# Two chained cross-attention layers: middle stage, second attention and last stage in one block, first attention written out

### What does this kernel compute?

```python
# layer 0: 16 heads of 16, key mask, then an MLP
x = layer_norm(hidden, ln1_w, ln1_b)
q, k, v = x @ q_w + q_b, ctx @ k_w + k_b, ctx @ v_w + v_b
attn = softmax(where(mask, q k^T / 4, min))
hidden = (attn v) @ cproj_w + cproj_b + residual
y = gelu_tanh(layer_norm(hidden, ln2_w, ln2_b) @ fc_w + fc_b)      # 256 -> 1024
hidden = hidden + y @ proj_w + proj_b
# layer 1: 32 query heads of 8 on 8 key heads, additive mask
q, k, v = hidden @ Wq + bq, ctx @ Wk + bk, ctx @ Wv + bv
attn = softmax(q k^T / sqrt(8) + mask)                             # mask [56, 1500] per batch
out = (attn v) @ Wo + bo + hidden
return (out - mean) * rsqrt(var + eps) * gamma + beta
```

### What was edited?

`middle`, `attention1` and `last` are replaced by one block, `fused1`. Its work is cut into pairs of batches (112 tokens). The middle stage of pairs 0 and 1 runs before the first unit of attention; that of pair p+2 runs in chosen slots of the attention of pair p, and the last stage of pair p-1 too. All of it uses the one PSUM bank `pj`. The sums of the second attention stay in SBUF (`ot_pair`), and so do the rows between the layers (`out`, four buffers); the split queries still go through DRAM. The GELU is written with Tanh on ScalarE and four VectorE operations per half, and the square roots are replaced by Newton steps on VectorE. Both attentions are written out for all passes, with constants in every wait, and in the second one the extra `nop` after waits is gone.

```diff
 # attention0
         def iterations(eng, body):
-            body(-1)
-            body(0)
-            with eng.Fori(1, NI - 2) as i:
+            for i in range(-1, NI):
                 body(i)
-            body(NI - 2)
-            body(NI - 1)
...
-def attention1(nc, q_stack, ctx_t, amask, wk, bk, wv, ones_d, eye_d, i2_d, ident_d, o_t):
+def fused1(nc, d):
...
+    MID = {"sums": 1, "o_t": 4, "cproj": 9, "y_t": 13, "fc0": 18, "fc1": 20, "proj": 24, "x_t": 27, "q": 29}
+    MID_FIRST = {"sums": 1, "o_t": 2, "cproj": 3, "y_t": 5, "fc0": 6, "fc1": 8, "proj": 12, "x_t": 14, "q": 15}
+    LAST = {"sums": 5, "o_t": 8, "oproj": 15}
...
+        def middles(p, stage, at):
+            if p < 0:
+                return tuple(m for m in range(2) if MID_FIRST[stage] + 15 * m == at)
+            return (p + 2,) if MID[stage] == at and p + 2 < PAIRS else ()
+        def slots():
+            for b in range(-2, B):
+                for k in range(16):
+                    yield b, 4 * b + k // 4, k % 4, b // 2, 16 * (b % 2) + k
...
+            def normalize_rows(dst, src, st, ag, rs, eps, signal):
+                step(nc.vector.bn_stats(st[0:S], src[0:S]))
+                dve.wait_ge(s_dv, steps[0])
+                step(nc.vector.bn_aggr(ag[0:S], st[0:S]))
...
+                for three in (3.0, 12.0, 768.0):
+                    step(nc.vector.scalar_tensor_tensor(out=square[0:S], in0=rs[0:S], scalar=rs[0:S, 0:1], in1=scaled[0:S],
+                                                        op0=ALU.mult, op1=ALU.mult))
+                    dve.wait_ge(s_dv, steps[0])
+                    step(nc.vector.scalar_tensor_tensor(out=rs[0:S], in0=square[0:S], scalar=-three, in1=rs[0:S],
+                                                        op0=ALU.add, op1=ALU.mult))
+                    dve.wait_ge(s_dv, steps[0])
...
+            def hidden(p):
+                dve.wait_ge(s_cp, p + 1)
+                dve.wait_ge(s_xb, p + 1)
+                nc.vector.tensor_tensor(hid[0:S], pj[0:S, 0:D], x_b[p % 2][0:S], ALU.add).then_inc(s_hid, 1)
+                dve.wait_ge(s_hid, p + 1)
+                normalize_rows(y_n, hid, stats, aggr, rstd, L0.eps, s_yn)
...
+            for b, w, ss, p, at in slots():          # VectorE
+                t = 4 * w + ss + LEAD
+                if unit_in(t // NSS):
+                    reduce_pair(t // NSS, t % NSS)
+                    if t % NSS == 3:
+                        split_max(t // NSS)
+                for m in middles(p, "sums", at - 1):
+                    dve.wait_ge(s_sum, m + 1)
+                    divide(o_n, inv, L0.heads, L0.hd, s_on)
+                for m in middles(p, "cproj", at - 1):
+                    hidden(m)
...
+            def project_columns(src, weight, first, count):
+                for j in range(count):
+                    for kt in range(KT):
+                        mm = nc.tensor.matmul(pj[:, j * S:(j + 1) * S], weight[:, kt, (first + j) * 128:(first + j + 1) * 128],
+                                              src[:, kt, :], start=(kt == 0), stop=(kt == KT - 1))
...
+            def middle_fc(p, h):
+                bank_free()
+                pe.wait_ge(s_yt, 2 * p + 2)
+                project_columns(y_t, wf, 4 * h, 4).then_inc(s_fc, 1)
+                read_by(s_fx, 4 * (2 * p + h + 1))
...
+            for b, w, ss, p, at in slots():          # TensorE
+                t = 4 * w + ss + LEAD
+                if unit_in(t // NSS):
+                    max_scores(t // NSS, t % NSS)
+                if unit_in(w):
+                    for j in range(3):
+                        exp_scores(w, 3 * ss + j)
...
+                for m in middles(p, "sums", at):
+                    middle_sums(m)
+                for m in middles(p, "o_t", at):
+                    middle_o_t(m)
...
+                for m in lasts(p, "oproj", at):
+                    last_oproj(m)
+                if ss == 3 and unit_in(w + 1):
+                    transpose_max(w + 1)
```

More of the change, by code:

```diff
@@ L1121, in attention1 @@
     HK = ly.hk
+    PAIRS = B // 2
+    S = SUB
+    MF = INNER // 128
     PROD = slice(64, 112)
@@ L1130, in sb, with two @@
             return ctx.enter_context(nc.sbuf_tensor("a1_" + name, shape, dt))
+        def two(name, shape, dt=F32):
+            return [sb(f"{name}{i}", shape, dt) for i in range(2)]
         def pb(name, shape):
@@ L1139, in attention1 @@
         stack_q = [sb(f"stack_q{i}", [128, HU, 64], BF16) for i in range(4)]
[L1140 to L1143, removed]
+        stack_m = two("stack_m", [128, LKP], BF16)
+        mask_f = two("mask_f", [128, LK])
+        mask_p2 = two("mask_p2_", [128, LK], BF16)
+        split_rest = sb("split_rest", [128, LK])
         i2 = sb("i2", [128, COLS], BF16)
[L1145 to L1149, removed]
+        ctxt = two("ctxt", [128, KT, LK])
+        kv32 = two("kv32_", [128, LKP])
+        k_parts = two("k_parts", [64, 3, LK], BF16)
+        v_sb = two("v_sb", [128, NKT, ly.kv, VW])
         probs = [sb(f"probs{i}", [128, COLS]) for i in range(NP)]
-        ot_sb = [sb(f"ot_sb{i}", [128, 2, LQ]) for i in range(2)]
+        ot_pair = two("ot_pair", [128, 2 * UB, S])
         w_sb = sb("w_sb", [128, KT, 2, ly.kvd])
@@ L1231, in _ @@
                 sp.dma_start(dst, src).then_inc(s_weights, 16)
+            for p in range(2):
+                load_middle(p)
+            load_mask(0, 0)
             for s in range(4):
[L1233 to L1235 removed]
+                sp.dma_start(stack_q[s][3:3 + LQ, :, 0:LQ], d["eye"].rearrange("p (h q) -> p h q", h=HU)
+                             ).then_inc(s_rows, 16)
             load_ctx(1, 1)
@@ L1238, in _ @@
             sp.wait_ge(s_init, MEMSETS)
[L1239 to L1255, removed]
+            sp.wait_ge(s_rows, 16 * 12)
+            for b in range(-2, B):
+                p = b // 2
+                for u in range(UB):
+                    w = UB * b + u
+                    if u == 0 and b % 2 == 0 and p >= 0 and p + 1 < PAIRS:
+                        store_queries(p + 1)
+                    if u == 0 and batch_in(b + 3) and b + 3 >= 2:
+                        wait(sp, s_kd, NCH * (b + 2))
+                        load_ctx(b + 3, (b + 3) % 2)
+                    if b == -2 and u == 3:
+                        store_queries(0)
+                    if unit_in(w + 4):
+                        load_stack(w + 4)
+                    if u == 2 and batch_in(b + 2) and b + 2 >= 2:
+                        sp.wait_ge(s_mxd, SLOTS * UB * (b + 1))
+                        load_mask(b + 2, b % 2)
+                    if u == 1 and b % 2 == 1 and p + 3 < PAIRS and p + 3 >= 2:
+                        sp.wait_ge(s_sum, p + 2)
+                        sp.wait_ge(s_xb, p + 2)
+                        load_middle(p + 3)
+                    if u == 3 and b % 2 == 1 and p >= 1:
+                        store_out(p - 1)
+            store_out(PAIRS - 1)
+            for x in range(2):
+                sp.wait_ge(s_outst[x], 16 * (PAIRS // 2))
         @block.gpsimd
@@ L1294, in split_keys @@
[L1294 to L1303, removed]
+                pool.wait_ge(s_kp, 4 * n + 1)
+                nc.gpsimd.tensor_tensor(rest, src, parts[:, 0], ALU.subtract).then_inc(s_kp, 1)
+                pool.wait_ge(s_kp, 4 * n + 2)
@@ new lines, in bias_out, with scale_y @@
+            def bias_out(p):
+                pool.wait_ge(s_x1, p + 1)
+                wait(pool, s_h1, p - 1)
+                nc.gpsimd.tensor_tensor(out_b[p % 2][0:S], out[p % 4][0:S], bo[0:S], ALU.add).then_inc(s_outb, 1)
+            def scale_y(p):
+                y = y1[p % 2][0:S]
+                pool.wait_ge(s_y1, p + 1)
+                nc.gpsimd.tensor_tensor(y, y, ga[0:S], ALU.mult).then_inc(s_yf, 1)
+                pool.wait_ge(s_yf, 2 * p + 1)
+                nc.gpsimd.tensor_tensor(y, y, be[0:S], ALU.add).then_inc(s_yf, 1)
+                pool.wait_ge(s_yf, 2 * p + 2)
@@ new lines, in _ @@
+            pool.wait_ge(s_mid_w, 16 * len(mid_weights))
+            for p in range(2):
+                bias_x(p)
+            for b in range(-2, B):
+                p = b // 2
+                if b % 2 == 0 and p >= 1:
+                    bias_out(p - 1)
+                if batch_in(b + 1):
+                    split_mask(b + 1)
+                if b % 2 == 0 and p >= 0 and p + 2 < PAIRS:
+                    bias_x(p + 2)
+                if b % 2 == 1 and p >= 1:
+                    scale_y(p - 1)
+                if batch_in(b + 2):
+                    split_keys(b + 2)
@@ new lines, in bias_fc, with tanh @@
+            def bias_fc(p, h):
+                act.wait_ge(s_fc, 2 * p + h + 1)
+                for j in range(4):
+                    nc.scalar.activation(fx[h][:, j, :], pj[:, j * S:(j + 1) * S], ACT.Identity,
+                                         bias=bf[:, 4 * h + j:4 * h + j + 1]).then_inc(s_fx, 1)
+            def tanh(p, h):
+                act.wait_ge(s_fw, 2 * (2 * p + h) + 2)
```

(214 more changed lines are left out.)

752 lines of the change are left out of this document (262 added, 490 removed).

### What did one profiled run look like?

One profiled execution on the slowest core, in us unless ns is written; L12 is line 12 of the kernel. 1 busy time (PEld: TensorE's weight loads), 2 busy tenths in 40 slices (PEclk: granted clock), 3 DMA queues, 4 the chain that ended last, 5 costly groups with the idle time before them and its releaser, 6 DMA issues. The chain is left out here.

```text
span 3612.2 us, 112747 instructions
## 1 busy us (share of the span) xinstructions
PE 3257.2 (90%) x43360; PEld 1963.7 (54%) x43360; DVE 2021.0 (56%) x4800; ACT 1454.4 (40%) x3126; POOL 1403.1 (39%) x1106
## 2 busy tenths in 40 slices
PE   2899989898989999968579999999999999999977
PEld 1465656555655566646335555555555555555546
DVE  4444434343434444424257777676767767777745
ACT  0233333333333333410035555555555555555540
POOL 0654545353544455300054444443434344444400
PEclk7999999998999999978879999999999999999996
DMA  5676656566656666531234433343333334333332
GB/s 133 150 166 152 159 130 158 135 152 146 153 131 161 142 168 150 113 96 41 72 109 107 108 94 99 102 109 87 100 108 96 99 96 109 92 100 105 74 80 84
DMA packets 309869, 421.41 MB, mean 117 GB/s; under 512 B 177160, under 2 KB 212616, under 8 KB 309320
## 3 DMA queue, kind: packets, MB, share of 16 engines
q1 hardware_dynamic: 249944, 396.77, 44.5%
q10 hardware_dynamic: 59376, 17.11, 2.3%
HBM read 159.22 MB, written 25.69 MB: 51 GB/s over the span
## 5 line engine op out<-in xcount | busy, mean ns | idle before, releaser
L1402 DVE CUSTOM_DVE_ANT_0 a_mx<-a_mx,a_mask_f 128x500 f32<-128x500 f32 x1536 | 1001.1, 709 | 451.1 <-PE a_mx L1424 444.9
L1350 ACT ACTIVATE a_probs<-a_ex 128x448 f32<-128x448 f32 x1536 | 726.7, 545 | 641.6 <-PE a_ex L1441 641.3
L988 DVE TENSOR_REDUCE a_neg_max<-a_mx 128x1 f32<-128x1500 f32 x256 | 440.5, 1721 | 675.0 <-PE a_mx L1012 675.0
L1441 PE MATMUL a_ex<-a_stack_q,a_stack_k 112*128 112x224 bf16 x3072 | 553.0, 261 | 0.0
L1438 PE MATMUL a_ex<-a_i,a_stack_m 120*128 120x448 bf16 x1536 | 552.6, 360 | 0.3 <-ACT a_stack_q L1358 0.3
L936 ACT ACTIVATE a_probs<-a_ex 128x448 f32<-128x448 f32 x768 | 363.2, 548 | 438.4 <-PE a_ex L1024 437.8
L1424 PE MATMUL a_mx<-a_stack_k,a_stack_q 48*128 48x500 bf16 x1536 | 431.0, 380 | 46.2 <-DVE a_pair_max L1402 17.8
L1078 PE MATMUL a_pj<-a_ctxt,a_w_sb 128*128 128x512 f32 (+1 forms) x768 | 374.9, 611 | 60.4 <-DVE a_identb L957 38.6
L1064 PE MATMUL a_pj<-a_w_sb,a_ctxt 128*128 128x256 f32 (+1 forms) x1536 | 404.4, 408 | 18.8 <-issue 10.0
L1463 PE MATMUL a_pv<-a_probs,a_v_sb 128*9 128x112 f32 x12288 | 403.4, 261 | 0.0
L1441 PEld LDWEIGHTS a_ex<-a_stack_q,a_stack_k 112*128 112x128 bf16 x3072 | 304.1, 99 | 147.4 <-issue 5.8
(11 more groups left out here) (138 smaller groups left out, 3634.6 us busy)
## 6 DMA issues: line engine op xcount, KB each, us to landing
a_stack_k<-a_k_parts SPq DMA_DIRECT2D x384, 375.0 KB
a_ctxt<-in_ctx_t SPq DMA_DIRECT2D x64, 1500.0 KB, 7.0
a_stack_k<-a_mask_p SPq DMA_DIRECT2D x128, 328.1 KB
a_stack_k<-a_k_parts SPq DMA_DIRECT2D x768, 46.9 KB
a_mask_f<-in_amask SPq DMA_DIRECT2D x64, 328.1 KB
o_t<-a_ot_sb ACTq DMA_DIRECT2D x192, 56.0 KB, 2.3
l_ot<-o_t SPq DMA_DIRECT2D x4, 1792.0 KB, 9.4
a_kmask<-in_kmask SPq DMA_DIRECT2D x32, 187.5 KB, 6.4
```

The costliest lines, as they stand in the source:

```text
L988: nc.vector.tensor_reduce(neg_max[w % 2][:, pair:pair + 1], mx[:, :, 0:CH], AX.XY, ALU.max, negate=True).then_inc(s_mxd, 1)
L1350: nc.scalar.activation(probs[(3 * ss + j) % NP][:], ex[j][:, 0:COLS], ACT.Exp).then_inc(s_exp, 1)
L1402: nc.vector.tensor_tensor_reduce(out=mx[c][:, 0:CH], in0=mx[c][:, 0:CH], in1=mask_f[x][:, c * CH:(c + 1) * CH], scale=1.0, scalar=-3.40282 ...
L1441: mm = nc.tensor.matmul(bank[:, g * 4 * LQ:(g + 1) * 4 * LQ], stack_k[s][0:ROWS_EXP, g, keys], stack_q[s][0:ROWS_EXP, 4 * g:4 * g + 4, 0:L ...
```

### How fast was the old version?

| what | before |
|---|---|
| median time of three runs | 3604.39 us (3602.02 to 3611.12) |
| the profiled execution, its own time | 3614.1 us |
| its span in the trace | 3612.2 us |
| PE busy | 3257.2 us (90%) |
| DVE / ACT / POOL busy | 2021.0 / 1454.4 / 1403.1 us |
| last matmul of the first attention | about 1543 us |
| first and last matmul of the middle stage | 1566.4 and about 1769 us |
| first matmul of the second attention | 1804.5 us |
| last stage | about 3503 us to the end |

### Did it help?

New time over old: 1.0037, so close to no change.

The changed kernel takes 3615.44 us (median of 20 runs, 3606.21 to 3638.03) against 3604.25 us for the kernel before in the same comparison (20 runs). The ratio is 1.0037, with a 95% interval from 1.0021 to 1.0052: slower by about a third of a per cent. The forecast was 3455 us.

The account below looks back on a forecast made before the run. TensorE was taken to bound both attentions, busy 46 to 50 us of every 50 us window. 3604 - 70 - 40 - 175 - 85 + 185 + 40 = 3459, say 3455 us, range 3365 to 3545 us.

Parts of the forecast that it names:

- TensorE waiting for late maxima: Second attention: VectorE's norm chain, some 5 us twice a pair, comes between maxima reductions; adds 40 us of TensorE waiting.
- Loops written out: Both attentions: written-out passes run matmuls faster than looped ones; 70 us gone in the first, 40 us in the second.
- The stretch between the attentions: From 1543 to 1850 us, 307 us until TensorE fills its window again; an estimated 130 us stays, 175 us go.
- The last stage: Behind the second attention: takes 109 us; one pair's chain of some 20 us remains, 85 us go.
- TensorE work moved into the second attention: Middle and last stage work at full clock plus extra weight loads, less the pairs outside: about 185 us added on TensorE.
- the way to the other side: VectorE limits the second attention, each pair losing 18 us rather than 2.5 to late maxima: about 3700 us; slower 0.05.
- the price: Second attention: each pair of batches loses 2.5 us to late maxima, within the 40 us added for TensorE waiting.

### Why was the prediction wrong?

The kernel was forecast at 3455 us (3365 to 3545) and took 3615 us. The terms outside the second attention came within 15 us; inside it one was far off, the one for TensorE waiting for late maxima.

- **Loops written out.** Expected: 70 us in the first attention and 40 us in the second, from the matmuls per window inside and outside the hardware loop. (The prediction opened with TensorE busy 46 to 50 us of every 50; its own row at the end of a pass, 650 to 700 us, has 40.09. Nothing in the sum rests on that sentence.) Measured: the first attention ends 60 us earlier (1483 us instead of 1544 us). With the loops written out and nothing fused the kernel took 3537 us, 67 us less, of which the second attention gave 21 us. There 40 us was twice too much.
- **The stretch between the attentions.** Expected 175 us less; 306 us became 117 us, 189 us less.
- **The last stage.** Expected 85 us less; the 110 us behind the last attention matmul became 13 us, 97 us less.
- **TensorE work moved into the second attention.** Expected 185 us. TensorE's time there less idle time and less half of the time at half clock rose from 1596 to 1771 us, by 175 us. The term was sized well.
- **TensorE waiting for late maxima: the step that failed.** I expected 40 us, from the plain length of the norm's chain on VectorE, some 5 us twice a pair of batches, and nothing for the clock. TensorE's idle time in the stretch rose by 64 us (32 to 96), and its time at 1.2 GHz from 45 to 266 us, which costs up to another 111 us. So this term was 175 us, and that is after the 21 us that writing out the passes saves in the same stretch; without them it is nearer 195 us, an estimate. Late maxima had been named as the way to the other side, with 18 us a pair; measured it is (64 + 111) / 16 = 11 us a pair. The stretch up to the last attention matmul became 360 us longer instead of the 185 us that the terms for it came to (185 + 40 - 40), and 60 + 189 + 97 = 346 us of gain elsewhere don't cover that.

What I had not put into the term is where the lateness comes from. The middle and last stages bring VectorE some 20 operations a pair with two inputs in SBUF (Newton steps, GELU, query splits). When GpSimd is in one of its 1.4 to 3.3 us passes over 1500 columns, such an operation ends only with GpSimd's: one number per partition took 2.88 us instead of 0.22. The maxima behind it in VectorE's queue are then late, and with three PSUM banks `mx` for the scores TensorE can go on for one slot only (three of the matmuls that the maxima are taken from, and what goes with them), 2.7 us at full clock. The waits then bring TensorE down to half clock, in pieces of mostly 7 to 14 us.

That VectorE's small operations are held by GpSimd's long ones is the main cause of the missing gain, and it was isolated on the chip. With GpSimd's splits shortened to 32 columns from batch 6 on (which leaves out a part of the computation) and every other instruction kept, the changed kernel took 3484 us, 132 us less, while the same shortening in the kernel before won only 21 us. The waits for maxima fell from 95 to 37 us and the half-clock time from 266 to 93 us.

The rest is smaller. With short splits in both kernels the change gains 100 us (3583 to 3484), where 149 us were forecast. So about 111 us (132 less 21) of the 160 us missed are this contention; how the other 50 us divide was not isolated. A part is the plain length of VectorE's chains, which alone the forecast had priced, at 2.5 us a pair: where no long split ran any more, TensorE still waited 1.9 us a pair for maxima and lost up to 2.1 us a pair to low clock. The first of these fits the price; the clock was left out. Another part is the second attention's loops, worth 21 us instead of 40.

The sign stood in the trace of the kernel before and was not read: the split of the maxima on VectorE, 128x4 numbers, had a mean of 609 ns with a median of 164 and a largest of 2997 (the view of the line gives shortest, median and longest in ns).

```profile
L1386 DVE TENSOR_TENSOR a_neg_rest<-a_neg_max,a_neg_parts x128: 161/164/2997, 1841.0 to 3488.8; 128x4 f32<-128x4 f32 x128
```

A mean nearly four times the median in an operation of fixed size says that something else holds it up. It cost little there: 21 us in all, by the run with short splits.

### What carries over to other kernels?

Before work is moved into the gaps of an engine off the critical path, look at how evenly it serves the critical one: with three buffers between VectorE and TensorE, a burst of 4 us between two reductions counts, though VectorE is busy only 72% of the stretch (1436 of 2000 us), as it was before (73%). Compare mean, median and maximum of small VectorE operations with GpSimd's timeline; if they end together, small steps with two SBUF inputs cost what GpSimd's operation costs, and avoiding the second input in one line moves the wait to the next line that is exposed: with the Newton steps alone rewritten to one tensor input the kernel took 3591 us, 24 us less. Count each wait of TensorE with the half-clock time behind it: here 64 us of idle time came with up to 111 us of it.

### What did the runs show of the hardware?

- Small VectorE operations with two SBUF inputs that were held by a GpSimd pass over 1500 columns ended 12 to 28 ns after it: 90 of 91 such executions in three lines of the changed kernel, among them 0.85, 1.28 and 2.88 us for 112x1 numbers that need 0.22 us. The 91st ended 0.79 us before the end of a 4 us GpSimd tensor_scalar. Of the 128x448 operations at the end of the GELU, 0.62 us when free, 18 were held; 17 of them ended 0.48 us after GpSimd's, and one 0.33 us before the end of such a tensor_scalar.
- VectorE's reductions of the maxima, with one input in PSUM and one in SBUF, were never held: all 1536 took 672 to 722 ns in both kernels.
- A tensor_scalar of 112x1 numbers with pointer scalars was never held up (192 executions, 212 to 275 ns), one of 112x256 float32 numbers from SBUF to SBUF was (up to 2711 ns, 412 when free). The Trainium skill, "SBUF — State Buffer", section "Who interferes with whom", counts tensor_scalar among the operations that can enter a mode with both ports and then contend with GpSimd; the wide one agrees with that.
- The end of a hardware loop's pass cost more than its idle time. TensorE sat idle 6.5 and 7.1 us at two of them in the first attention, and then ran at half clock for 13.7 and 10.2 us. With both attentions written out and nothing fused, the time at half clock in the first attention, from 120 us on, fell from 92 to 24 us, and in the changed kernel to 17 us.
